# Modulation as rows with one-column stationary operands, stood up by eight small products, and own tokens ahead of the first key block

## The edit

The sections `sa` and `ca` are made as rows: the 128 x 1 column of the condition is the stationary operand and the weights stream past it, 256 columns at a time, so that each section is a row of 512 on one partition. ScalarE copies it to SBUF, and eight products of K = 1 (each takes 128 numbers of the row as stationary operand and a single one as the moving) stand it up into the eight columns. They are placed behind the turning of the own tokens. The own tokens are modulated before VectorE takes the statistics of block 1, and ScalarE does its part in the same order. The second pair of sections, which was one job at key tile 13 of the last pair, becomes three jobs at tiles 9, 11 and 13, with VectorE copying the rows.

```diff
@@ -88,7 +88,7 @@
 
 
 
-MOD_JOBS = {0: [("mod", 0)], 3: [("mod", 1)], 13: [("mod", 2)]}
+MOD_JOBS = {0: [("mod", 0)], 3: [("mod", 1)], 9: [("mod", 2)], 11: [("mod", 3)], 13: [("mod", 4)]}
 
 LAST_S = {}
 LAST_V = {1: [("z", 0)], 2: [("z", 1)], 4: [("z", 2)], 5: [("z", 3)], 6: [("sums", 0)], 7: [("out", 0)], 8: [("out", 1)], 9: [("out", 2)],
@@ -129,7 +129,7 @@
 
 def x_sequence():
 
-    seq = [("cols", 0, 0)] + FIRST_QUERIES
+    seq = [("row", 0, 0), ("row", 0, 1), ("cols", 0, 0)] + FIRST_QUERIES
     for i in range(G + 1):
         for phase in "SV":
             for k in range(KT):
@@ -278,6 +278,8 @@
     rstd = put("rstd", [P, nrow], F32, region(nrow * 4))
     sc16 = put("sc16", [P, NW, 4], F16, stats_at)
     sc32 = put("sc32", [P, NW, 4], F32, region(NW * 16))
+    mod_row = put("mod_row", [1, 2, D], F32, xn_at)
+    mod_row2 = put("mod_row2", [1, 2, D], F32, qt_at)
     nmr = put("nmr", [P, nrow], F32, region(nrow * 4))
     warm = put("warm", [P, 1], F32, region(4))
     ss = put("ss", [P, QT], F32, region(8))
@@ -334,6 +336,7 @@
     raw_loaded = [sem(f"raw_loaded{n}") for n in range(RAW)]
     mask_step, silu_ready, wide_ready = sem("mask_step"), sem("silu_ready"), sem("wide_ready")
     ident_step, gated_o = sem("ident_step"), sem("gated_o")
+    row_ready, row_copied = sem("row_ready"), sem("row_copied")
     cols_ready, cols_copied = sem("cols_ready"), sem("cols_copied")
     stats_ready, aggr_ready, var_ready, std_ready = sem("stats_ready"), sem("aggr_ready"), sem("var_ready"), sem("std_ready")
     rstd_ready, nmr_ready = sem("rstd_ready"), sem("nmr_ready")
@@ -396,7 +399,7 @@
     def evacuated(job):
 
         name, g, part = job
-        return {"cols": lambda: (cols_copied, 2), "q": lambda: (q_lo, PAIR * g + part + 1),
+        return {"row": lambda: (row_copied, part + 1), "cols": lambda: (cols_copied, 2), "q": lambda: (q_lo, PAIR * g + part + 1),
                 "qp": lambda: (qf_copied, 2 * PAIR * g + part + 1), "range": lambda: (range_read, g + 1),
                 "ranges": lambda: (range_ready, g + 1), "mod": lambda: (mods_copied, part + 1), "turn": lambda: (most_ready, g + 1),
                 "spread": lambda: (top_copied, g + 1), "sums": lambda: (recip_ready, g + 1),
@@ -519,16 +522,23 @@
             n = X_AT[job]
             if n >= 2:
                 pe.wait_ge(*evacuated(X_SEQ[n - 2]))
+            if job[0] == "cols":
+                pe.wait_ge(row_copied, 2)
             return x_bank(job)
 
-        def columns(bank, weights, loaded):
-
-            for s in range(2):
-                for a in range(DC):
-                    pe.wait_ge(loaded[s][a * 2 // DC], 16)
-                    for c in range(DC):
-                        last = nc.tensor.matmul(bank[:, s * DC + a:s * DC + a + 1], weights[s][:, c, chunk(a)],
-                                                c_silu[:, c:c + 1], start=(c == 0), stop=(c == DC - 1))
+        def section_row(bank, weights, loaded):
+
+            for half in range(2):
+                pe.wait_ge(loaded[half], 16)
+                at = slice(half * D // 2, (half + 1) * D // 2)
+                for c in range(DC):
+                    last = nc.tensor.matmul(bank[0:1, at], c_silu[:, c:c + 1], weights[:, c, at], start=(c == 0), stop=(c == DC - 1))
+            return last
+
+        def stand_up(bank, row):
+
+            for n in range(2 * DC):
+                last = nc.tensor.matmul(bank[:, n:n + 1], row[0:1, n // DC, chunk(n % DC)], ones[0:1, 0:1], start=True, stop=True)
             return last
 
         def turn_tokens(B, c):
@@ -667,8 +677,12 @@
         def second_mods(_, part):
 
             bank = spare_bank(("mod", G, part))
-            if part == 2:
-                columns(bank, wm2, [[mod_loaded[2]] * 2, [mod_loaded[3]] * 2]).then_inc(mods_ready, 1)
+            if part in (2, 3):
+                section_row(bank, wm2[part - 2], [mod_loaded[part]] * 2).then_inc(mods_ready, 1)
+                return
+            if part == 4:
+                pe.wait_ge(mods_copied, 4)
+                stand_up(bank, mod_row2).then_inc(mods_ready, 1)
                 return
             pe.wait_ge(wide_ready, DC)
             pe.wait_ge(mod_loaded[part], 16)
@@ -714,9 +728,11 @@
 
         pe.wait_ge(consts, 3)
         pe.wait_ge(silu_ready, 1)
-        columns(x_bank(("cols", 0, 0)), [wm[:, n, :, :] for n in range(2)], mod_half).then_inc(cols_ready, 1)
+        for s in range(2):
+            section_row(x_bank(("row", 0, s)), wm[:, s, :, :], mod_half[s]).then_inc(row_ready, 1)
         for c in range(DC):
             turn_tokens(0, c)
+        stand_up(spare_bank(("cols", 0, 0)), mod_row).then_inc(cols_ready, 1)
         for c in range(DC):
             turn_tokens(1, c)
         for job in FIRST_QUERIES:
@@ -915,12 +931,15 @@
 
         act.wait_ge(c_loaded, 16)
         nc.scalar.activation(c_silu[:, :], c_in[:, :], ACT.Silu).then_inc(silu_ready, 1)
+        for s in range(2):
+            act.wait_ge(row_ready, s + 1)
+            nc.scalar.activation(mod_row[:, s, :], x_bank(("row", 0, s))[0:1, :], ACT.Copy).then_inc(row_copied, 1)
         roots(0)
         normalise_odd(0)
+        for c in range(DC):
+            modulate_hi(0, c)
         roots(1)
         normalise_odd(1)
-        for c in range(DC):
-            modulate_hi(0, c)
         for c in range(DC):
             modulate_hi(1, c)
         query_hi(0, 0)
@@ -1235,9 +1254,15 @@
             stt(out=gates[k][:, :], in0=gate_t[:, 0, :], scalar=-1.0, in1=gate_t[:, 1, :], op0=ALU.add, op1=ALU.mult) \
                 .then_inc(mods_copied, 1)
 
+        def second_row(s):
+            dve.wait_ge(mods_ready, 3 + s)
+            if s == 0:
+                dve.wait_ge(mods_copied, 2)
+            nc.vector.tensor_copy(mod_row2[:, s, :], x_bank(("mod", G, 2 + s))[0:1, :]).then_inc(mods_copied, 1)
+
         def second_columns():
-            dve.wait_ge(mods_ready, 3)
-            bank = x_bank(("mod", G, 2))
+            dve.wait_ge(mods_ready, 5)
+            bank = x_bank(("mod", G, 4))
             nc.vector.tensor_copy(cols[:, 2, :], bank[:, 0:DC])
             ts(cols[:, 3, :], bank[:, DC:2 * DC], 1.0, None, ALU.add).then_inc(mods_copied, 1)
 
@@ -1296,8 +1321,6 @@
             nc.vector.tensor_copy(mask16[:, j, :], mask[:, :]).then_inc(mask_step, 1)
         block_statistics(0)
         normalise_even(0)
-        block_statistics(1)
-        normalise_even(1)
         dve.wait_ge(cols_ready, 1)
         bank = x_bank(("cols", 0, 0))
         nc.vector.tensor_copy(cols[:, 0, :], bank[:, 0:DC]).then_inc(cols_copied, 1)
@@ -1307,6 +1330,8 @@
             modulate(0, c)
             if c % 2 == 0:
                 own_tokens_lo(c)
+        block_statistics(1)
+        normalise_even(1)
         block_statistics(2)
         modulate(1, 0)
         modulate(1, 1)
@@ -1373,7 +1398,8 @@
                         normalise_even(4)
                 other_jobs(LAST_S_AFTER if i == G else of_turn(i, S_AFTER, S_AFTER_FIRST, S_AFTER_SECOND), i, "S", k)
                 if i == G - 1 and k in MOD_JOBS:
-                    second_columns() if k == max(MOD_JOBS) else gate(list(MOD_JOBS).index(k))
+                    part = MOD_JOBS[k][0][1]
+                    gate(part) if part < 2 else second_row(part - 2) if part < 4 else second_columns()
             if i < G:
                 overall_maxima(i)
                 if 0 < i < G - 1:
```

## What the kernel has to compute

```python
mod = (silu(c) @ wmod).reshape(1, 6, 1, -1)          # wmod 512 x 3072
sa, ca, ga, sb, cb, gb = (mod[:, n] for n in range(6))
ga, gb = [(2 * (g >= 0) - 1) * maximum(abs(g), 0.25) for g in (ga, gb)]
h = layernorm(x) * (1 + ca) + sa                     # x 1 x 2048 x 512
k, q, v = h @ W_K, h @ W_Q, h @ W_V                  # 16 heads of 128
scores = k q^T, causal mask, softmax(scores / sqrt(128))
x = x + ga * (attn @ v -> z) @ W_O
h = layernorm(x) * (1 + cb) + sb
y = (silu(h @ w_gate) * (h @ w_up)) @ w_down         # FP4 weights, inner size 1408
x = x + gb * y / rms(y)
```

## Where the time went without the edit

| | us |
|---|---|
| median of 3 runs (lowest, highest) | 688.13 (687.87, 689.8) |
| the profiled execution, its own time | 684.89 |
| its span, slowest core | 682.8 |
| TensorE busy | 610.1 (89%) |
| VectorE busy | 452.2 (66%) |
| ScalarE busy | 302.7 (44%) |
| GpSimd busy | 317.2 (46%) |
| VectorE's normalising of block 1 ends | 23.77 |
| VectorE modulates the own tokens | 24.96 to 28.04 |

### Its profile

The page is one execution under the profiler, slowest core; times in us unless marked ns, Lnnn a source line. Parts: engine busy times, 40 slices in busy tenths (PEclk is TensorE's granted clock), DMA queues, the critical chain, the costliest instruction groups (busy, mean ns, idle before and its releaser), DMA issues.

```text
span 682.8 us, 12446 instructions; the slowest of 8 cores (678.8 to 682.8 us)
## 1 busy us (share of the span) xinstructions
PE 610.1 (89%) x4734; PEld 453.5 (66%) x4734; DVE 452.2 (66%) x826; ACT 302.7 (44%) x667; POOL 317.2 (46%) x351
## 2 busy tenths in 40 slices
PE   5868988998999899979996999899899996975996
PEld 5845855774777586748574857686558774764684
DVE  1789567778467745974696569556954286265785
ACT  1446795444324532534353335434322055241775
POOL 1564624675245434643563256234602345463672
PEclk9999999998999999999999999999999798998899
DMA  8720100120221012001200220122131100010000
GB/s 223 247 84 1 33 1 17 41 69 24 53 62 32 17 47 63 2 15 48 63 2 15 69 63 2 31 73 84 63 123 32 32 1 1 1 32 0 1 1 31
DMA packets 20378, 30.74 MB, mean 45 GB/s; under 512 B 4704, under 2 KB 7264, under 8 KB 20320
## 3 DMA queue, kind: packets, MB, share of 16 engines
q1 hardware_dynamic: 20320, 29.96, 15.1%
HBM read 29.43 MB, written 0.52 MB: 44 GB/s over the span
## 4 chain that ended last, share of the span: by engine, by line
PE 58%; DVE 26%; ACT 7%; issue 5%; DMA 2%; POOL 1%; SPq 1%; DVEq 0%; POOLq 0%; ACTq 0%
DVE prob_lo L1173 7%; DVE score L1167 7%; PE ps_s L65 6%; PE ps_s L66 6%; PE ps_s L67 6%; PE ps_x L65 5%; PE ps_u L65 5%; PE ps_u L67 5%; PE ps_u L66 5%; PE ps_x L66 4%; PE ps_x L67 4%; DVE qp_lo L1141 3%; PE ps_s L695 2%; DMA x_in<-in_x 2%; DVE top L1153 2%
## 5 line engine op out<-in xcount | busy, mean ns | idle before, releaser
L65 PE MATMUL ps_s<-qp_hi,hT_hi 128*128 128x320 f16 (+15 forms) x512 | 137.9, 286 | 14.1 <-ACT score L864 13.1
L66 PE MATMUL ps_s<-qp_lo,hT_hi 128*128 128x320 f16 (+15 forms) x512 | 136.8, 284 | 0.0
L67 PE MATMUL ps_s<-qp_hi,hT_lo 128*128 128x320 f16 (+15 forms) x512 | 136.6, 284 | 0.0
L1526 POOL TENSOR_TENSOR acc<-acc,score 128x480 f32<-128x480 f32 (+14 forms) x120 | 107.5, 896 | 61.3 <-ACT score L881 50.3
L65 PE MATMUL ps_u<-prob_hi,rows 128*128 128x320 f16 (+15 forms) x512 | 132.5, 279 | 0.0
L66 PE MATMUL ps_u<-prob_lo,rows 128*128 128x320 f16 (+15 forms) x512 | 132.0, 279 | 0.0
L1153 DVE TENSOR_TENSOR top<-top,score 128x480 f32<-128x480 f32 (+14 forms) x120 | 66.8, 556 | 98.4 <-ACT score L864 97.6
L67 PE MATMUL ps_u<-prob_hi,rows 128*128 128x320 f16 (+15 forms) x512 | 131.6, 279 | 0.0
L864 ACT ACTIVATE score<-ps_s,q_back 128x512 f32<-128x512 f32 (+15 forms) x128 | 61.7, 486 | 131.5 <-PE ps_s L591 129.8
L1167 DVE TENSOR_TENSOR score<-score,top_row 128x512 f32<-128x512 f32 (+15 forms) x128 | 89.1, 705 | 24.5 <-ACT top_row L871 24.5
L880 ACT ACTIVATE prob_hi<-score 128x512 f16<-128x512 f32 (+15 forms) x128 | 54.7, 427 | 63.3 <-DVE score L1167 62.8
(11 more groups left out here) (205 smaller groups left out, 1273.0 us busy)
## 6 DMA issues: line engine op xcount, KB each, us to landing
w_raw<-in_w_all SPq DMA_DIRECT2D x64, 256.0 KB, 2.6
wm<-in_w_mod SPq DMA_DIRECT2D x4, 512.0 KB, 7.9
x_in<-in_x SPq DMA_DIRECT2D x2, 1024.0 KB, 10.3
xr<-in_x SPq DMA_DIRECT2D x2, 1024.0 KB, 13.1
wm_a<-in_w_mod SPq DMA_DIRECT2D x2, 1024.0 KB, 6.8
wm_b<-in_w_mod SPq DMA_DIRECT2D x2, 1024.0 KB, 7.7
gu_words<-in_gu_packed SPq DMA_DIRECT2D x1, 704.0 KB, 5.8
x_mine<-in_x_own SPq DMA_DIRECT2D x1, 512.0 KB, 10.9
```

What stands on the lines that cost most here:

```text
L65: nc.tensor.matmul(dst, stat[0], mov[0], start=start, stop=False)
L66: nc.tensor.matmul(dst, stat[0], mov[1], start=False, stop=False)
L67: return nc.tensor.matmul(dst, stat[1], mov[0], start=False, stop=stop)
L1526: tt(acc[:, :, STEP * k:], acc[:, :, STEP * k:], tile_view(score, k), ALU.add).then_inc(acc_step, 1)
```

## A guess before measuring

The prediction took the chain of waits to bound the kernel, with VectorE the busy engine at the start. It summed 688.1 + 5 - 2 to 691.0 us, between 686.5 and 695.5.

## On the chip

Slower: a run takes 0.98% more time than it did.

The changed kernel took 695.78 us (median of 4 runs, 695.27 to 696.53) against 688.96 us before (4 runs in the same comparison, 687.87 to 690.49): 6.8 us more, ratio 1.0098 with a 95% interval of 1.0072 to 1.0124. It is slower. In some executions of these kernels pairs of cores ran at a granted clock of 0.81 for some 160 us and took about 10 us longer, and a ratio given with an interval leaves out those that were lengthened most. The profiled execution took 696.53 us, its slowest core spans 694.0 us. It is further from the profiled execution before (684.89 us, 3 us under the quickest of the four timed ones) than the two medians are from each other: by the median of the eight cores the spans are 681.9 and 691.1 us.

The account below looks back on a forecast made before the run.

Parts of the forecast that it names:

- 5 us lost at the start: Start: block one's turning and the first queries come 5 to 6 us later, on a chain without slack; counted as 5.
- 2 won late: Before the last values: two sections made as rows instead of columns save TensorE 2 us, less if the clock falls.
- when the columns are ready: Start: rows of some 9 us, 2 of turning, 2 to 3 of products; columns ready at about 23 to 25 us.
- slow rows: Start: two rows take up to 13.7 us, instead of some 9, if TensorE's clock does not rise early.
- The two terms behind: Start, after the columns: 3.1 us of modulating, then 4.5 us of block one's statistics and normalising, ending at about 31.5.
- The strongest way to the other side: Rows warm TensorE's clock, columns by 21.5 us, queries 2 us late, late stage gives 5: 685 us; faster: 0.14.
- The late part: Before the last values: rows of about 4.2 us each plus 1 us standing up; 12 minus 9.5, counted 2 us won.

## Looking back

### Why the prediction was wrong

It said slower, and why: key block 1 is held back behind the own tokens, and the first queries stand behind its turning. That held. The size did not: 3 us of loss were forecast (691.0 us, range 686.5 to 695.5), 6.8 were measured, and 695.78 us lies just above the range. Of the two terms, 5 us lost at the start and 2 won late, it was the first that was wrong: the start lost 9.0 us.

**The main cause.** The kernel lost its time in the first 59 us, by one wait that two parts of the change make together. The modulation columns came late (copied at 25.8 us instead of 23.7), because the eight small products stood behind the turning of the own tokens, and the new order let VectorE do nothing else while it waited: it was idle for 5.46 us and began the statistics of key block 1 at 29.73 us instead of 19.25 (slowest core of each kernel). The first score was copied 9.0 us later (median of the cores, 58.7 against 49.7), and the turning of key block 1 had begun 9.0 us later too (34.9 against 25.9). On the one core whose columns came earliest, at 23.3 us, the first score was the earliest too, at 56.0. With the eight products moved ahead of the turning and all else as changed, it was copied at 53.4 us, 5.3 earlier; with the old order as well, at 50.5 us, and that kernel took 685.21 us against 687.55 of the kernel before beside it (ratio 0.9987, 0.9965 to 1.0009). So, taken back one after the other, 5.3 us come from the place of the products, 2.9 from the order (53.4 - 50.5) and 0.8 from the rows as such; the last is little more than the 0.3 and 0.4 us by which this mark differed between two traces with the same start.

**The parts do not add.** With the new order alone the first score came 3.7 us late, with the rows and their products at the start alone 1.4: together 5.1, where the whole change cost 9.0. Late columns cost little as long as VectorE has the statistics of block 1 to do in that time (it waited 0.70 us), and much once the order has taken that work away.

**The failed step: the 5 us for the start, and in them when the columns are ready.** The prediction had the columns ready at 23 to 25 us, VectorE modulating the own tokens for 3.1 us and block 1's statistics begun at about 27 and done at 31.5. It had the length of the rows right (9 us forecast, 8.97 measured). But rows of 9 us, 2 us of turning and 2 to 3 of products, from 7.4 us on, end at 20.4 to 21.4 us; that 23 to 25 was nearer to the 25.8 measured was luck, as the room had been left for slow rows. What the prediction put at nothing is the wait between rows and turning. The turning could not follow the rows: on the slowest core the own tokens were normalised only at 20.7 us. ScalarE's row copy (to 16.95) and its table load (16.96, 1.28 us) stood ahead of the square root, which began at 18.26 instead of 17.41; by the median of the cores it was 18.5 instead of 16.8. Behind it, and on this core of the changed kernel alone, a small step of VectorE took 1.20 us instead of 0.16: it ended, at 19.90, with an instruction of GpSimd that had begun just before it (18.61 to 19.87). TensorE waited 4.56 us before the turning, its clock fell to the lower of its two levels, and the products then took 3.57 us and not 1.91. So 20.88, 1.3 us of turning and 3.57 of products give 25.8.

The two terms behind were short as well. From the columns to block 1's statistics it was 3.9 us (25.81 to 29.73) and not 3.1, which leaves out the copy and the wait for ScalarE's first piece. The 4.5 us for block 1 were 5.1 (29.73 to ScalarE's end at 34.87); they had been so before (19.25 to 24.40), and 4.5 was VectorE's part alone. The turning of block 1 began at 34.97 where 31.5 was forecast, and these 3.5 us are most of what the start was mis-sized by (9.0 against 5).

**The strongest way to the other side** was rows that warm the clock at once and give columns by 21.5 us. The rows did warm it, and they were done by 16.3 us, but the columns stood in the queue all the same. Even with the columns copied at 20.67 us, as with the products ahead of the turning, the first score stayed 3.7 us behind, not 2.

**The late part** was forecast to give back 2 us, with 4.2 us for a row and 1 us for standing up; they took 3.61 and 1.91. Alone in the kernel before, the three jobs cut the stretch from tile 8's scores to the first value sum from 21.0 to 18.6 us on a core with its full clock, and 1.2 us were left of it at the end of the span (630.3 against 631.5 us after the first score). With the products ahead of the turning and the old order it was 1.1 (630.4). The mechanism held: the granted clock stayed at 1.00 where it had fallen to 0.54 under the columns. In the profiled execution of the changed kernel the gain hardly shows: four cores ran about 15 us of that phase at a granted clock near 0.81 and had 632.8 us left after their first score, the other four 630.9. 9.0 lost less 1.2 to 2.4 won gives 6.6 to 7.8 us; 6.8 was measured, and the interval of the ratio allows 5.0 to 8.5. This sum is rough, since the 9.0 is of two profiled executions, whose spans lie further apart than the timed medians (681.9 and 691.1 us by the median of the cores).

### What to carry to other kernels

Before an operation is made the only thing that an in-order engine waits for, look at when its last input is made, and at every instruction that stands ahead of that one on its own engine. A faster producer is worth nothing while the small step that hands its result on is queued behind something that waits for other data: moving one line was worth 5.3 us at the first score here. And time the parts of a change together too, since a delay that one order of work hides is paid in full in another.

### What was not expected of the hardware

- One-column products behind loads of 128 columns kept TensorE busy and did not raise its clock. In the kernel before, 64 such records took 13.78 us without a gap, each record 342 to 352 ns, where later 32 took 3.71 us and 250 ns each. The granted clock is printed as 1.00 for the first stretch too, so at the very start of a trace the durations are the better witness. Late in the kernel before, TensorE was busy without a gap from 525.0 to 536.0 us, from 525.8 on with this form; up to 529.4 the granted clock was 1.00, behind it 0.54. Streamed as rows of 256, the same weights had the full clock for most of their time: the longest record took 634 ns and the median is 379, as in the rows made late at full clock. Tallies of core 6, two of the kernel before and two of the changed one (min/median/max ns, first and last start):

```profile
L530 PE MATMUL ps_x<-c_silu,wm x64: 342/352/352, 7.7 to 21.1; 128*128 128x1 f32 x64
L530 PE MATMUL ps_x<-c_silu,wm_a x32: 250/250/250, 525.8 to 529.3; 128*128 128x1 f32 x32
...
L535 PE MATMUL ps_x<-wm,c_silu x32: 379/379/634, 6.8 to 16.1; 128*1 128x256 f32 x32
...
L535 PE MATMUL ps_x<-wm_a,c_silu x16: 377/379/379, 529.8 to 533.0; 128*1 128x256 f32 x16
```

- The clock went back in one short wait. Windows of the changed kernel on core 6, granted clock behind POOL:

```profile
7.30:16.50 9.20, 9.20 (x32) 2.92 (x29) 2.42 (x5) 0.59 (x1) 1.62 (x2) 1.00 0.98 299
16.50:20.80 4.30, 0.78 (x5) 0.79 (x5) 1.07 (x4) 2.88 (x4) 2.84 (x5) 0.80 0.71 201
20.80:26.00 5.20, 4.68 (x22) 4.26 (x20) 0.23 (x2) 0.15 (x1) 2.99 (x3) 0.50 0.94 272
```

  From 16.5 to 20.0 us TensorE is idle, and the turning and standing up run at 0.50, 1.2 GHz. The Trainium skill, "TensorE: Matmul & The Clock Gate", section "What's actually happening", has the throttled state as the default that activity releases; the idle stretch here agrees. The columns of the kernel before do not: their 13.78 us of records without a gap ran at half speed to the end.
- A third level, 0.81, held for 145 us and longer on some cores of a die and not on others. Core 0 and core 2 of the kernel before with only the order changed:

```profile
55.00:200.00 145.00, 143.32 (x1074) 104.00 (x1072) 97.56 (x176) 82.01 (x165) 69.61 (x72) 0.81 0.12 32
```

```profile
55.00:200.00 145.00, 132.08 (x1163) 99.20 (x1162) 103.73 (x184) 83.90 (x172) 70.12 (x72) 0.98 0.13 32
```

  The same page of the Trainium skill, under "Seeing it yourself", tells of a peak-current limiter at 13/16 of the clock, 81.2%, that takes a whole die. The level agrees with the 0.81 here; the extent does not, since in that run cores 0 and 1 had a mean clock of 0.896 while cores 2 and 3 of the same die had 0.956 and 0.952.
- ScalarE's table load for the square root took 1.28 us in the kernel before and in the changed one. Before, it ran at 2.75 us under a wait; behind the row copies it runs at 16.96 (slowest core), on the way to the first square root.
- Small VectorE steps on 128 x 2 numbers, 0.16 us long as a rule, took 1.1 to 1.2 us where they began just behind a TENSOR_TENSOR of GpSimd, and ended with it. On the slowest core of the changed kernel one ran from 18.70 to 19.90 us, GpSimd's from 18.61 to 19.87; another from 16.75 to 17.96, GpSimd's from 16.68 to 17.94. In the kernel before it was 16.30 to 17.38 and 16.09 to 17.35. The two engines worked on different tiles.
